# Pacing the embedding gathers of a recommendation tower by marks of TensorE's progress

**Trace summary.** One profiled execution on the slowest core, in us unless ns is written; L12 is line 12 of the kernel. 1 busy time (PEld: TensorE's weight loads), 2 busy tenths in 40 slices (PEclk: granted clock), 3 DMA queues, 4 the chain that ended last, 5 costly groups with the idle time before them and its releaser, 6 DMA issues.

```text
span 539.4 us, 14925 instructions
## 1 busy us (share of the span) xinstructions
PE 463.3 (86%) x5558; PEld 403.9 (75%) x5558; DVE 298.0 (55%) x1297; ACT 167.5 (31%) x323; POOL 236.0 (44%) x249
## 2 busy tenths in 40 slices
PE   1868779877788899798998799977997899999987
PEld 0656669666687789686896689866896789998866
DVE  2886798634676339535384545663395545961130
ACT  3644534212232125111341124311251124423211
POOL 5676756565555542656035550565325650000010
PEclk9997699788798799977998989988999799999999
DMA  4445222111231122111121122111221111001010
GB/s 110 141 153 159 61 39 87 23 23 26 56 99 23 21 59 90 21 24 32 42 87 24 21 51 68 50 21 23 53 91 22 24 43 25 2 11 34 1 41 1
DMA packets 21114, 26.72 MB, mean 50 GB/s; under 512 B 9622, under 2 KB 13990, under 8 KB 20163
## 3 DMA queue, kind: packets, MB, share of 16 engines
q1 hardware_dynamic: 12786, 17.49, 9.9%
q0 software_dynamic: 7840, 8.04, 8.6%
q10 hardware_dynamic: 416, 0.24, 0.2%
HBM read 21.46 MB, written 0.08 MB: 40 GB/s over the span
## 4 chain that ended last, share of the span: by engine, by line
PE 80%; issue 10%; DVE 5%; ACT 2%; DMA 2%; SPq 1%; another core or an unknown queue 0%; DVEq 0%
PE turn_ps L345 42%; PE gram_ps L362 12%; PE mlp_ps L376 11%; PE mlp_ps L386 4%; PE mlp_ps L315 4%; DVE onehot L607 3%; PE mlp_ps L318 2%; DMA emb_t<-tbl 1%; PE mlp_ps L393 1%; PE mlp_ps L400 1%; PE gram_ps L331 1%; SPq L213 1%; ACT parts L494 1%; DVE split_sb L642 1%; ACT split_sb L535 1%
## 5 line engine op out<-in xcount | busy, mean ns | idle before, releaser
L278 POOL DMA_INDIRECT rows<-tbl,index x240 | 233.3, 972 | 213.7 <-issue 148.5
L345 PE MATMUL turn_ps<-split_sb,onehot 125*128 125x192 bf16 x2432 | 252.0, 265 | 20.0 <-DVE onehot L607 11.0
L607 DVE TENSOR_SCALAR onehot<-place,codes_sb 125x256 bf16<-125x256 f16 x1216 | 247.4, 289 | 13.4 <-PE turn_ps L345 11.5
L345 PEld LDWEIGHTS turn_ps<-split_sb,onehot 125*128 125x128 bf16 x2432 | 224.8, 106 | 33.9 <-issue 26.5
L494 ACT CAST parts<-turn_ps 128x384 bf16<-128x384 f32 x136 | 64.9, 478 | 151.9 <-PE turn_ps L345 124.4
L362 PE MATMUL gram_ps<-emb_t 64*64 64x64 f32 x2048 | 70.1, 231 | 35.3 <-issue 33.8
L362 PEld LDWEIGHTS gram_ps<-emb_t 64*64 64x64 f32 x2048 | 51.6, 136 | 54.1 <-issue 53.4
L592 DVE COPY_PREDICATED folded<-second_sb,gram_ps 128x512 f32<-128x512 int32 x32 | 23.0, 720 | 120.2 <-ACT folded L487 96.2
L376 PE MATMUL mlp_ps<-pairs,w_sb 128*128 128x256 f32 x256 | 58.5, 387 | 0.7 <-DVE pairs L669 0.7
L376 PEld LDWEIGHTS mlp_ps<-pairs,w_sb 128*128 128x128 f32 x256 | 49.5, 196 | 7.5 <-DVE pairs L669 0.9
L487 ACT COPY folded<-gram_ps 128x512 f32<-128x512 f32 x32 | 18.7, 585 | 114.3 <-remote 89.1
(11 more groups left out here) (38 smaller groups left out, 133.9 us busy)
## 6 DMA issues: line engine op xcount, KB each, us to landing
place<-ids_scratch SPq DMA_DIRECT2D x6, 1062.5 KB
rows<-tbl,index POOLq DMA_INDIRECT x240
pairs<-folded SPq DMA_DIRECT2D x118, 32.0 KB
emb_t<-tbl SPq DMA_DIRECT2D x8, 250.0 KB
folded<-tbl SPq DMA_DIRECT2D x5, 312.5 KB
w_sb<-w SPq DMA_DIRECT2D x1, 1024.0 KB
y_room<-tbl SPq DMA_DIRECT2D x3, 312.5 KB
w_sb<-w SPq DMA_DIRECT2D x1, 512.0 KB
```

The lines of the kernel that those rows point to most:

```text
L278: nc.gpsimd.indirect_dma_start(rows[:, s % 2, slot - UNITS, t, :], None, tables[f][:, :], bass.IndirectOffsetOnAxis(index[:, s, t, f:f + 1 ...
L345: last = nc.tensor.matmul(turn_ps[:, n % 2].rearrange("p k b -> p (k b)")[:, t * PARTS * DIM:(t + 1) * PARTS * DIM], onehot[:, n % RING, c ...
L607: last = nc.vector.tensor_scalar(onehot[:, n % RING, c, :], place[:, parity, u, :], codes_sb[:, CODE_AT[SPAN[u]] + c:CODE_AT[SPAN[u]] + c ...
```

**Starting point.**

- time, median of 3 runs: 540.16 us (538.84 to 540.94)
- profiled execution, time / span: 541.19 us / 539.4 us
- PE busy: 463.3 us (86%)
- DVE, ACT, POOL busy: 298.0 / 167.5 / 236.0 us
- mean granted TensorE clock: 0.921
- chain that ended last: PE 80%, issue 10%, DVE 5%
- wait of Gram products for "issue": 33.8 us, 93 times, longest 0.5 us

**Task.**

```python
e = stack([tbl_f[ids[:, f]] for f in range(32)], axis=1)   # 2048 x 32 x 64
gram = einsum('bnd,bmd->bnm', e, e)
z = gram[:, rows, cols]                                    # upper triangle, 496 numbers
h = concatenate([z, dense_ctx], axis=1)                    # 512
h = maximum(h @ W_top1 + b_top1, 0)                        # 512
h = maximum(h @ W_top2 + b_top2, 0)                        # 256
y = h @ W_top3                                             # 1
```

**Modification.** A list of marks is made for each step: the semaphore counts that TensorE raises anyway at the end of its look-ups, transpose groups, Gram batches and layers, each with an assumed share of the step's time (16 for each 125-row chunk of a look-up, 60 for a transpose group, 130 for a Gram batch, 350 for half of the first layer and for the second, 90 for the third; 4572 in a full step). Gather number n of the 30 for step s waits, before it is issued, for the last mark at or before the point s - 1.5 + n/30, where s - 1.5 is half way through step s - 2; the head counts as step -1, and points before it have no wait. The gathers' other waits and the two register reads after each stay.

```diff
+LEAD = 0.5
+CHUNK_COST, TURN_COST, GRAM_COST, LAYER_COST, LAST_COST = 16, 60, 130, 350, 90
...
+        def pe_marks(s):
+            if s < 0:
+                return [(lookup_ready, u + 1, (u + 1) / UNITS) for u in range(UNITS)]
+            marks = []
+            for g in range(GROUPS):
+                marks += [(lookup_ready, UNITS * (s + 1) + u + 1, CHUNK_COST * SPAN[u]) for u in TURN_UNITS[g]]
+                marks.append((turned, GROUPS * s + g + 1, TURN_COST))
+            for k in range(SLOTS):
+                marks += [(lookup_ready, UNITS * (s + 1) + u + 1, CHUNK_COST * SPAN[u]) for u in GRAM_UNITS[k]]
+                if s and k in LAYER1_BEFORE:
+                    marks.append((layer1_ready, 2 * (s - 1) + LAYER1_BEFORE.index(k) + 1, LAYER_COST))
+                if s and k == LAYER2_BEFORE:
+                    marks.append((layer2_ready, s, LAYER_COST))
+                if s and k == LAYER3_BEFORE:
+                    marks.append((layer3_ready, s, LAST_COST))
+                if k in GRAM_IN_SLOT:
+                    marks.append((gram_ready, GRAM_BATCHES * s + k + 1, GRAM_COST))
+            done = np.cumsum([mark[2] for mark in marks])
+            return [(semaphore, value, end / done[-1]) for (semaphore, value, _), end in zip(marks, done)]
+
+        def mark_at(where):
+            s = math.floor(where)
+            passed = [(semaphore, value) for semaphore, value, end in pe_marks(s) if end <= where - s]
+            if passed:
+                return passed[-1]
+            return pe_marks(s - 1)[-1][:2] if s >= 0 else None
...
                     for t in range(TILES):
+                        where = s - 1 - LEAD + (TILES * (slot - begin) + t) / (TILES * (FIELDS - begin))
+                        mark = mark_at(where) if where > -1 else None
+                        if mark:
+                            pool.wait_ge(*mark)
                         nc.gpsimd.indirect_dma_start(
```

More of the change, by code:

```diff
@@ L1 @@
 from contextlib import ExitStack
+import math
 import numpy as np
```

**Effect.** The edit saved 10.0% of the run time.

The changed kernel takes 486.24 us (median of 4 runs, 485.5 to 487.01); the ratio to the kernel before is 0.900, 95% interval 0.898 to 0.903.

The account below looks back on a forecast made before the run. TensorE was taken to bound the middle of the kernel, slowed by gathers. 540 us, less 28 in steps 1 to 5, plus 5 in step 6, gave 517 us, with a range of 492 to 542.

Parts of the forecast that it names:

- That gathers break the Gram batches, and that moving them helps: Step 2's Gram stretch takes 34.3 us against step 6's 16.3 without gathers; moving gathers out saves together 28 us.
- I take 15: Gathers left in each Gram stretch of steps 1 to 5: 12.4 released by cost share, plus a few spilling in.
- At 0.8 us each: Price of a gather in a Gram stretch: 18 us lost to 22 gathers; seven fewer give about 5.7 us a step.
- A broken batch also holds its own mark back: In the Gram batches, a delayed mark stops gathers piling onto the broken batch; no separate size given.
- nearly free: Gathers moved into transposes and layers were taken to cost almost nothing there.
- Step 6 pays 5 us: Step 7's gathers now reach half through step 6; some 6 in its Gram stretch cost 5 us.
- Step 0 and the head I leave unchanged: Step 0 and the head, before step 1, were forecast to keep their times.
- The way to slower, that GpSimd falls behind the marks and breaks transposes: Steps 1 to 6 lose 3 us each, plus step 6's 5 us, giving 563 us; slower had chance 0.17.

**Why the prediction was right in kind and too small.**

The main cause of the 54 us: gathers that run while TensorE computes Gram batches break them, and the change let fewer gathers fall there, 23 inside the batches of steps 1 to 5 instead of 52. A Gram stretch goes from a step's first Gram product to its first layer: four batches of 64 products, with look-ups between them. In the two traces these stretches of steps 1 to 5 hold 58 gathers instead of 100 and take 113.1 us instead of 159.5. An unbroken stretch takes 16.25 us, so the loss went from 78.3 us (0.78 us a gather) to 31.8 us (0.55 us a gather): 46.4 us less, where 28 were forecast. Another 15 us, forecast as nothing, came from step 0, the head and the start of step 1.

That it is the gathers shows piece by piece in the timelines of TensorE and GpSimd. In the batches of steps 1 to 5 of the kernel before, TensorE has 75 idle pieces of over 0.15 us. Every one begins 0.22 to 0.45 us or 0.86 to 1.12 us after the start of the gather that was issued last, and none in between, though gathers come 1.57 us apart.

- **That gathers break the Gram batches, and that moving them helps:** right. TensorE's unexplained idle times in the Gram products fell from 33.8 to 20.2 us, and every kernel that changed where the gathers run was faster than the kernel before on its chip.
- **"I take 15" gathers left in a Gram stretch, 7 fewer:** too many left; it was 11 to 12, and 8.4 fewer on average, as the 22 gathers of step 2 were the most of the five steps. The share of 1896 of 4572 counts the look-ups of units 7 and 8, which run ahead of a step's first Gram product (in step 6 they are the 32 products from 463.34 us, the batch begins at 466.07); without their 256 it is 1640, which releases 10.8 gathers, and less than one more spilled in. At the old price 42 gathers fewer are 33 us; the forecast had 28.
- **"At 0.8 us each":** this is one of two steps that failed. The price was taken as fixed for each gather of a stretch, and it fell by 0.23 us for the 58 gathers that stayed, another 13.6 us. A gather costs most where it starts inside a batch: divided by those alone, the loss was 78.3 / 52 = 1.5 us before and 31.8 / 23 = 1.4 us after, so at 1.5 us the 29 gathers that left the batches would make 44 of the 46 us. In the further kernels with the same register reads that price was 1.1 to 1.5 us, while the loss divided by all gathers of the stretches ranged from 0.35 to 0.91 us. The count was made afterwards and no run varied it alone, and a broken batch, lasting longer, also catches more gathers. Part of either price is TensorE's clock. Behind a broken batch of the kernel before, look-ups of 40 products took 6.16 us, with a granted clock of 0.54 in that piece (231.32 to 237.41 us), instead of 3.47 us at full clock; after the change the clock in the Gram stretches is 0.93 or full, where it was 0.83 to 0.90. By the timelines, the batches, each from its first product to the next look-up, went from 77.8 to 50.3 us, and the look-ups between them, which have no more work than before, from 81.7 to 62.8 us. The Trainium skill's page "TensorE: Matmul & The Clock Gate" (Part 1) says that the default state of the array's clock is throttled and that activity releases it. This trace agrees, with 1.00 in a stretch without gathers and 0.54 behind a broken batch.
- **"A broken batch also holds its own mark back":** right in direction. Measured on another occasion, the changed kernel had 22 of 57 gathers start inside a batch; with every mark but those at the ends of the batches it was 36 of 60, and the stretches took 9 us longer.
- **Transposes and layers "nearly free" for the gathers:** true of the change (the transposes of steps 2 to 5 stay at 16.5 us, the layers of steps 1 to 5 together grow by 2 us), but only because the marks break the gathers up there too. With a single wait at the first gather of a step, and the other 29 back to back, the Gram stretches were as short as with every mark but those at the ends of the batches on the same chip (131.2 and 134.3 us). But the transposes and layers took 196.8 instead of 153.9 us, and the whole 563.4 instead of 517.7 us. TensorE stood still for up to 3.85 us ahead of a step's first transposes, which wait for ScalarE's copy of the last look-up; in step 3 that copy began 4.2 us after the look-up.
- **Step 6 pays 5 us:** right, 4.6 us, with 5 gathers in its Gram stretch; another run of the changed kernel paid 2.9 us.
- **"Step 0 and the head I leave unchanged":** this is the other step that failed, a term put at nothing without a reason, though the marks also hold the later gathers of step 0 and all of step 1's. It is worth 15 us together with the start of step 1. Step 0's Gram stretch lost 6 of its 24 gathers and 6.5 us, step 1's first transposes 5.1 us, the head 3.5 us. The head's part is not firm: another run of the changed kernel had a head 2.35 us longer.
- **The way to slower, that GpSimd falls behind the marks and breaks transposes:** not seen; it kept waiting for marks to the end of its gathers, and the transposes of step 6 too stay at 16.5 us.

Which part of the pacing does it was measured on one chip, where the kernel before took 536.0 us and the changed one 486.3. With only the waits for the ends of Gram batches it took 501.1 us: the Gram stretches were the shortest of the three (98.8 us), with 15 gathers inside batches, but gathers ran back to back elsewhere, and the transposes and layers took 28.5 us more. With every mark but those it took 492.0 us: nearly as many gathers in the Gram stretches, 9 us longer there, and the clock fell in three of the five. So either part alone brings most of the gain.

What stays open is how a gather keeps TensorE from issuing, and how the loss divides between these halts and the clock that falls behind them. It is not the register reads alone that halt TensorE: without them, marks in place, it still waited 23.4 us in 56 such pieces.

**What to carry to other kernels.**

A background engine that is only just fast enough still chooses where its idle time lies; pace it by the progress of the engine that it disturbs, so that its breaks fall into the stretch that suffers, and spread them over the others as well. Price a disturbance from rows at more than one spacing before multiplying, and count what hits the work that suffers: here, on one chip, a gather in a Gram stretch cost 0.76 us at a pitch of 1.57 us and 0.21 us at 2.11 us, and in another pair of kernels it was the gathers inside batches, 52 and 23, that went with the loss. Where a disturbed engine's clock falls, as here to 0.83 to 0.90, the price seen in a trace holds a part that can vanish when the disturbance thins out.

**What was unexpected of the hardware.**

- Indirect gathers halt TensorE's issue though neither waits for the other: Gram batches of 64 small products, 1.1 us when undisturbed, took up to 5.7 us in the kernel before. The halts come at two fixed places, some 0.3 and 0.9 us after a gather's start.
- With 30 gathers back to back TensorE stood still for up to 3.85 us ahead of the transposes, where ScalarE's copy of a finished look-up began some 4 us late instead of 0.04 us after it; with the gathers paced by all marks this wait was at most 0.95 us in steps 2 to 6.
- One more register read after each gather added 0.54 us to the pitch (2.11 instead of 1.57 us).
- The kernel before took 540, 584 and 536 us on the occasions of this study, while the changed kernel took 486.2 and 486.3 us on the two where it was run. The kernel with every mark but those at the ends of the Gram batches took 517.7 and 492.0 us on two chips.
